# Layer 0 with three weights buffers, one rotation buffer, and the next half batch's projections at quads 3, 5, 7 and 11

## What was changed

`probs` has three buffers instead of two, `sw` one instead of two. q, var, k and v are filled at quads 3, 5, 7 and 11 of every half batch; before they were at 1 (q), 3 (k), 5 (var) and 7 (v) for even half batches and two quads later for odd ones. The work behind them (rotate, inverse, normalise, values, gelu) is moved with them.

```diff
 def layer0_fill(H, n):
-    late = 2 * g
-    names = {1 + late: [("q", H + 1)], 3 + late: [("k", H + 1)], 5 + late: [("var", H - 1)], 7 + late: [("v", H + 1)]}.get(n, [])
+    names = {3: [("q", H + 1)], 5: [("var", H - 1)], 7: [("k", H + 1)], 11: [("v", H + 1)]}.get(n, [])
 ...
-        sw = L.sb("swapped", [P, 2, T])
+        sw = L.sb("swapped", [P, T])
-        probs = L.sb("probs", [P, 2, 4, BANK])
+        probs = L.sb("probs", [P, 3, 4, BANK])
 ...   # VectorE, rotate: sw[:, U % 2, s] becomes sw[:, s]
-                    if U >= 2:
-                        dve.wait_ge(rot_done, U - 1)
+                    if U >= 1:
+                        dve.wait_ge(rot_done, U)
 ...   # VectorE, weight: probs[:, N % 2, ...] becomes probs[:, N % 3, ...], as for TensorE and ScalarE
-                    if N >= 2:
-                        dve.wait_ge(weighed, N - 1)
-                        dve.wait_ge(sized, N - 1)
+                    if N >= 3:
+                        dve.wait_ge(weighed, N - 2)
+                        dve.wait_ge(sized, N - 2)
 ...
-                        if H > 0 and n == 7 + 2 * g:
+                        if H > 0 and n == 7:
                             normalise(H - 1)
 ...   # ScalarE
-                        if n == 6 + 2 * g and H > 0:
+                        if n == 6 and H > 0:
                             inverse(H - 1)
-                        if n == 7 + 2 * g and H + 1 < HALF_BATCHES:
+                        if n == 11 and H + 1 < HALF_BATCHES:
                             values(H + 1)
-                        if n == 8 + 2 * g and H > 0:
+                        if n == 8 and H > 0:
                             gelu(H - 1)
 ...   # GpSimd
-                        if n - 2 * g in (1, 3) and H + 1 < HALF_BATCHES:
-                            rotate(("q" if n - 2 * g == 1 else "k", H + 1))
+                        if n in (3, 7) and H + 1 < HALF_BATCHES:
+                            rotate(("q" if n == 3 else "k", H + 1))
```

More of the change, by code:

```diff
@@ L643, in weigh @@
                         i = nc.tensor.matmul(PS[a * HD:(a + 1) * HD, 6 * BANK:7 * BANK], V[:, J, h * HD:(h + 1) * HD],
-                                             probs[:, N % 2, a, :], start=(J == 0), stop=(J == NT - 1))
+                                             probs[:, N % 3, a, :], start=(J == 0), stop=(J == NT - 1))
                     i.then_inc(weighed, 1)
@@ L691, in rotate @@
                         s = slice(a * BANK, (a + 1) * BANK)
-                        nc.vector.stream_shuffle(sw[:, U % 2, s], ring.region(name)[:, s], [p ^ 1 for p in range(32)]).then_inc(sw_ready, 1)
+                        nc.vector.stream_shuffle(sw[:, s], ring.region(name)[:, s], [p ^ 1 for p in range(32)]).then_inc(sw_ready, 1)
                         i = nc.vector.tensor_tensor(by_row(qk[:, H % HALVES, U % 2, s]), by_row(ring.region(name)[:, s]),
@@ L731, in weight @@
                         h = 4 * g + 2 * p
-                        nc.vector.tensor_tensor(probs[:, N % 2, 2 * p:2 * p + 2, :], ring.region(name).rearrange("p (a n) -> p a n", a=2),
+                        nc.vector.tensor_tensor(probs[:, N % 3, 2 * p:2 * p + 2, :], ring.region(name).rearrange("p (a n) -> p a n", a=2),
                                                 decay[:, h:h + 2, s0:s0 + BANK], ALU.mult).then_inc(ring.took(name), 1)
@@ L779, in size @@
                         ring.is_taken(act, ("s", N, q))
-                    nc.scalar.activation(sizes[:, slot(N), :, :], probs[:, N % 2, :, :], ACT.Abs).then_inc(sized, 1)
+                    nc.scalar.activation(sizes[:, slot(N), :, :], probs[:, N % 3, :, :], ACT.Abs).then_inc(sized, 1)
                 def copy_output(k):
@@ L861, in rotate @@
                         s = slice(a * BANK, (a + 1) * BANK)
-                        i = nc.gpsimd.tensor_tensor(by_row(sw[:, U % 2, s]), by_row(sw[:, U % 2, s]), turned(1, a), ALU.mult)
+                        i = nc.gpsimd.tensor_tensor(by_row(sw[:, s]), by_row(sw[:, s]), turned(1, a), ALU.mult)
                     pstep(pool, i)
@@ L865, in rotate @@
                     to = qk[:, g, U % 2, :]
-                    i = nc.gpsimd.tensor_tensor(to, to, sw[:, U % 2, :], ALU.add)
+                    i = nc.gpsimd.tensor_tensor(to, to, sw[:, :], ALU.add)
                     if name[0] == "q":
```

## The computation

```python
q = (xf @ Wq.T)...; k = (xf @ Wk.T * SCALING)...; vr = (xf @ Wv.T)...   # each (B, H, L, 32)
qr = theta_shift(q, sin_q, cos_q)            # q * cos + rotate_every_two(q) * sin
kr = theta_shift(k, sin_k[None, None], cos_k[None, None])
qk = jnp.einsum('bhqd,bhkd->bhqk', qr, kr) * mask[None]
den = jnp.clip(jnp.abs(qk).sum(-1, keepdims=True), 1.0, 50000.0)
out = jnp.einsum('bhqk,bhkd->bhqd', qk / den, vr)
out = (out - mean(out)) / jnp.sqrt(var(out) + LN_EPS) * ln_g + ln_b      # per head
out = gelu(out.reshape(B, L, H * HD)) @ Wo.T
```

## Where the time went without the edit

| | before |
|---|---|
| time, median of 3 runs | 3395.98 us (3387.21 to 3409.24) |
| profiled execution, span | 3401.5 us |
| PE busy | 3075.4 us (90%) |
| DVE busy | 2193.4 us (64%) |
| ACT busy | 2038.7 us (60%) |
| POOL busy | 1165.8 us (34%) |

### Its profile

The page is one execution under the profiler, slowest core; times in us unless marked ns, Lnnn a source line. Parts: engine busy times, 40 slices in busy tenths (PEclk is TensorE's granted clock), DMA queues, the critical chain, the costliest instruction groups (busy, mean ns, idle before and its releaser), DMA issues. The chain is left out here.

```text
span 3401.5 us, 94014 instructions
## 1 busy us (share of the span) xinstructions
PE 3075.4 (90%) x38656; PEld 1731.0 (51%) x38656; DVE 2193.4 (64%) x5202; ACT 2038.7 (60%) x4412; POOL 1165.8 (34%) x1446
## 2 busy tenths in 40 slices
PE   6999999999975999999999877999995889999996
PEld 2333333333313656565555545777774566666664
DVE  5878878877753667767676643554554566666664
ACT  2667666766653555555655524566663677777774
POOL 3433434433311222122122202222222465555554
PEclk9999999999996999999999988999998999999998
DMA  6777788687763333233332214445444233333332
GB/s 203 159 173 158 164 178 182 140 184 160 150 141 107 67 88 78 67 82 80 85 73 76 73 41 163 141 149 163 148 134 154 62 93 115 112 117 114 114 98 80
DMA packets 299401, 413.96 MB, mean 122 GB/s; under 512 B 39120, under 2 KB 255968, under 8 KB 277984
## 3 DMA queue, kind: packets, MB, share of 16 engines
q1 hardware_dynamic: 275664, 272.15, 26.8%
q0 software_dynamic: 18432, 134.23, 19.8%
q10 hardware_dynamic: 4880, 1.57, 0.2%
HBM read 219.32 MB, written 53.81 MB: 80 GB/s over the span
## 5 line engine op out<-in xcount | busy, mean ns | idle before, releaser
L732 DVE TENSOR_TENSOR l_probs<-l_psum,l_decay 128x1024 f32<-128x1024 f32 x512 | 598.5, 1218 | 162.0 <-PE l_psum L628 149.6
L780 ACT ACTIVATE l_sizes<-l_probs 128x2048 f32<-128x2048 f32 x256 | 487.0, 1908 | 296.7 <-DVE l_probs L732 291.4
L1806 ACT ACTIVATE l_logits<-l_logits,l_low 128x100 f32<-128x100 f32 x1024 | 372.7, 366 | 205.9 <-DVE l_low L1786 205.0
L1813 POOL TENSOR_TENSOR l_logits<-l_logits,l_inv 128x400 f32<-128x400 f32 x256 | 234.7, 917 | 691.0 <-DVE l_inv L1792 686.6
L628 PE MATMUL l_psum<-l_qk 32*128 32x512 f32 x2048 | 338.4, 641 | 7.9 <-POOL l_qk L866 4.2
L881 POOL DMA_DIRECT2D l_sizes<-l_sizes x128 | 111.2, 869 | 548.1 <-ACT l_sizes L780 536.1
L1643 POOL TENSOR_TENSOR l_E<-l_E,l_causal 128x1024 f32<-128x1024 f32 x64 | 153.0, 2391 | 389.9 <-DVE l_x_act L1341 233.2
L643 PE MATMUL l_psum<-l_probs,l_V 128*32 128x512 f32 x2048 | 270.6, 600 | 1.8 <-DVE l_probs L732 1.6
L2753 POOL TENSOR_SCALAR l_soft<-l_dist,l_sharp,l_border 128x100 f32<-128x100 f32 x512 | 243.6, 497 | 0.1
L299 PE MATMUL l_psum<-l_xT,l_w_up 128*128 128x512 f32 x512 | 230.4, 603 | 13.2 <-DVE l_row_var L1399 13.1
L1748 PE MATMUL l_psum<-l_keys,l_q_blocks 128*64 128x100 f32 x4096 | 230.0, 253 | 3.9 <-issue 2.3
(11 more groups left out here) (247 smaller groups left out, 6085.1 us busy)
## 6 DMA issues: line engine op xcount, KB each, us to landing
l_sizes<-l_sizes POOLq DMA_DIRECT2D x128, 1024.0 KB, 7.5
l_V_windows<-v_image SPq DMA_DIRECT2D x512, 100.0 KB
l_V_windows<-v_padded SPq DMA_DIRECT2D x512, 100.0 KB
l_E<-rows_c SPq DMA_DIRECT2D x64, 512.0 KB, 5.9
l_xT<-y SPq DMA_DIRECT2D x24, 1024.0 KB, 5.2
y<-l_res SPq DMA_DIRECT2D x32, 512.0 KB, 3.2
l_e_everywhere<-rows_e SPq DMA_DIRECT2D x112, 128.0 KB, 5.7
l_xT<-x SPq DMA_DIRECT2D x8, 1024.0 KB, 10.8
```

The source lines that it names most:

```text
L732: nc.vector.tensor_tensor(probs[:, N % 2, 2 * p:2 * p + 2, :], ring.region(name).rearrange("p (a n) -> p a n", a=2), decay[:, h:h + 2, s0: ...
L780: nc.scalar.activation(sizes[:, slot(N), :, :], probs[:, N % 2, :, :], ACT.Abs).then_inc(sized, 1)
L1806: nc.scalar.activation(e, e, ACT.Exp, scale=-1.0, bias=self.low[:, N % 4, i:i + 1], accum_out=self.total[:, N % 4, i:i + 1]).then_inc(self ...
L1813: nc.gpsimd.tensor_tensor(p, p, self.inv[:, N % 4, :].unsqueeze(2).to_broadcast([P, STEP, NKEY]), ALU.mult).then_inc(self.p_ready, 1)
```

## A guess before measuring

The prediction took the matrix engine (TensorE) to set the pace where the change acts. Its terms, -17 + 10 + 8 = +1 us, were shaded to -4 for the third buffer's room to run ahead, giving 3392 us, range 3362 to 3418.

## Timing with the edit

New time over old: 1.011, so slower.

| | before | after |
|---|---|---|
| time, median of 4 runs | 3400.18 us (3387.21 to 3409.24) | 3442.97 us (3429.49 to 3452.32) |
| ratio to before | | 1.011 (95% interval 1.0076 to 1.0144) |
| profiled execution, span | 3401.5 us | 3427.7 us |
| first weights of layer 1 asked for (end of layer 0) | 1022.30 us | 1064.23 us |

What follows compares the result with a forecast made beforehand.

Steps and rivals of the forecast that it cites:

- TensorE bounds layer 0, and its stalls hide inside the score groups: Layer 0: TensorE needs 3.70 us a quad, VectorE 2.44; stalls hidden in score matmuls are about 0.16 us a quad.
- VectorE's wait at the variance grows to about 3 us and appears in the odd half batches: At the variance, behind q's rotation on GpSimd: VectorE's 1.45 us wait becomes about 3 us, in odd half batches too.
- 1.5 us of slack, so 0.6 us a half batch, 10 us in all: At the variance: after about 1.5 us of slack, VectorE's longer wait costs 16 x 0.6 = 10 us.
- The crowd on VectorE at quad 7 costs 8 us: Even half batches: k's rotation at quad 7, behind the next batch's moments, delays scores perhaps 1 us eight times; +8 us.
- Smaller waits give back 17 us: Layer 0: shorter waits for absolute values, V's copy and pair sums return 25 us, credited as 17.
- The other side: Variance stalls and clustered rotation reach TensorE fully, 3 us in each of 16 half batches: 3440 us; over 1% slower 0.07.

## Review

### Why the prediction was wrong

With three weights buffers, one rotation buffer and q, variance, k and v at quads 3, 5, 7 and 11 the kernel took 3443 us where before it took 3400; 3392 us, range 3362 to 3418, was forecast. The main cause: GpSimd makes the denominators that VectorE needs at the variance behind q's rotation in every half batch, VectorE waits 3.12 us for them, and TensorE, which sets the pace, stands with it. A half batch is one of layer 0's 16 steps of four heads; the even ones, all but the last, also hold the sums for the next batch's normalisation, its moments. With only GpSimd's row scale (1.9 us) moved behind the denominators, the wait was 1.52 us, layer 0 ended 25.9 us earlier of the 41.9 us it had lost, and the kernel took 3421 us.

- **TensorE bounds layer 0, and its stalls hide inside the score groups.** Right: the loss appeared as longer groups of scores (2.51 us against 1.14) and new gaps. The Trainium skill's page "Perfetto Trace Analysis" (section "Identifying the Most-Contended Engine") says that matmul busy time is a poor measure of how near TensorE is to its limit; the trace agrees, as TensorE counts as busy for 877 of the 900 us from 100 to 1000 us in the slower kernel and for 884 before: 7 us more idle, where layer 0 took 42 us longer.
- **VectorE's wait at the variance grows to about 3 us and appears in the odd half batches.** Right, 3.12 us in all but the last two, where before it was 1.45 us in the even ones and none in the odd.
- **1.5 us of slack, so 0.6 us a half batch, 10 us in all.** This is the step that failed, the price of the longer wait at the variance. The odd half batches, which have no moments and hardly any low clock in the kernels compared here, take 58.4 us with no wait, 58.8 with 1.52 us and 60.4 with 3.12 us: 1.60 us more of waiting cost 1.6 us, so by these three only about 1.1 us is slack. This is read to a few tenths only: with the variance one quad later and a wait of 0.86 us they took 59.0 us. The forecast's own numbers gave more than it charged: 3 less 1.5 is 1.5 us, not 0.6. The term was 26 us or more, not 10. A longer wait cost even more than itself: with one pass more on GpSimd ahead of the denominators (wait 5.12 us, 30 us more in sum) layer 0 ended 60 us later still and the kernel took 3498 us.
- **Part of the loss is the clock, which the forecast left out.** TensorE's granted clock fell to 0.50, its 1.2 GHz level, for 3.4 us (once 6.8) in each of seven even half batches, after the 1.12 us gap and a stretched group of scores, and in three of them only after a second, shorter one (0.69 us). In sum it was low for 31 us against 7 before, and for 17 us with the wait shortened to 1.52 us. Where one kernel has half batches of one kind with and without 3.4 us of it, those with it were 0.7 to 1.5 us longer; for the 24 us more that makes 5 to 11 of the 41.9 us, an estimate, and they are held in the 25.9 us above and the 12.9 us below. The four k projections that it stretched took 7.3 us more than their usual 3.67 us each, but that isn't what it cost: two of these half batches took 63.7 us, less than the 64.5 to 64.6 us of those where it fell later. The Trainium skill's page "TensorE: Matmul & The Clock Gate" (section "What's actually happening") says the array's clock has only two levels; the windows that lie wholly in a stretch, 0.50 and 1.00, agree.
- **The crowd on VectorE at quad 7 costs 8 us.** Right in kind, 12.9 us in size. With k moved to quad 11 and v back to quad 7 in the even half batches, on top of the shortened wait, layer 0 ended 12.9 us earlier and the kernel took 3404 us, as before the change. The same move in all half batches with the wait left at 3.12 us gave nothing in sum (layer 0 ended at 1064.2 us both times), but the clock was low for 47 us there instead of 31, and the two even half batches that it spared took 62.1 us. So the crowd costs time there too, and the two costs don't simply add.
- **Smaller waits give back 17 us.** This was not borne out. The waits shrank, VectorE's for ScalarE from 9.0 to 4.3 us, TensorE's for the pair sums from 6.2 to 2.9 and for the copy of V from 5.2 to none between 100 and 880 us. But with both pairs of buffers put back layer 0 ended within 1 us of the changed kernel: VectorE's 12 us less of waiting for ScalarE turned into 10 us more of waiting for TensorE. VectorE isn't the bound here, and it got that time as idle time. What the other two waits gave back was not isolated; in the best kernel, with v back at quad 7 in the even half batches, the wait for the copy of V was 6.5 us again (100 to 960 us), and layer 0 still ended 12.9 us earlier.
- **The other side.** The rival, the variance's stall and the clustered rotation reaching TensorE in full with nothing given back, 3440 us, is nearest to what happened; an outcome that slow had been given 0.07. That it meets the time within 3 us is in part luck: it charged 3 us to each of 16 half batches, where the odd ones lost 2.0 us and the even ones 4.1.

Of the 3.1 us that are left between the best of these kernels and before (1025.4 against 1022.3 us), 2.1 us are there at the first squares already (104.34 against 102.26 us), ahead of any variance. The rest is 0.4 us in most odd half batches and low stretches of the clock that fall at other places; none of it was tried.

### What to carry to other kernels

Before moving a piece of work, follow for each consumer what the slowest in-order engine does ahead of its producer: here q's rotation and row scale, 7.0 us of GpSimd's work, stood before two short passes (1.65 us) that VectorE and, behind it, the pace-setting engine needed. Don't grant slack by feel; read it from places where the same wait already occurs in different lengths. Gains on engines that don't set the pace should be counted as zero until the pace-setter's own waits name them. And before two trace readings are compared, look at the granted clock of both: one of the moves here gained about 2 us in each even half batch whose clock stayed up, and nothing in sum.

### What was not expected of the hardware

TensorE's clock fell after short stalls. A gap of 1.12 us with a stretched group of scores behind it (2.26 us against 1.14 where the clock stayed up) was followed within the same half batch by 3.4 us at 0.50 of its clock (once 6.8), in all seven even half batches, in three of them after a second stall, and after the same gap and group in none of the odd ones. With a 3.11 us gap it fell for about 6 us (0.50 in the three windows from 592 to 598 us), in odd half batches too. So adding 2.0 us of wait in 15 half batches lengthened layer 0 by 60 us, not by 30, while the time at the low clock rose from 31 to 105 us.
